# Five hand-written orders of one attention-and-feed-forward kernel, rearranged

## The chip, the cores and the metric

The kernel runs on one Trainium2 chip, on 8 cores, each with its own slice of the rows and no traffic between cores. A core has five engines that run side by side, each through its own list of instructions in order: TensorE (PE in the profile; PEld is its weight load), VectorE (DVE), ScalarE (ACT), GpSimd (POOL) and SyncE (SP, which here only issues DMAs). They meet at semaphores. The metric is device time in microseconds (us) of the slowest of the 8 cores.

## What is computed

```python
x = x + cross_attention(layernorm(x), ctx, mask, Wq, bq, Wk, bk, Wv, bv, Wo, bo)   # 77 keys
x = x + ffn(layernorm(x), w_fc, b_fc, w_proj, b_proj)

def block_quant(v, m_bits=3, bk=32):       # blocks of 32 along the last dim
    amax  = max(abs(vb)); e = floor(log2(amax)); scale = exp2(e - m_bits)
    return round(vb / scale) * scale
def ffn(x):                                # 512 -> 2048 -> 512
    h = gelu(block_quant(x) @ block_quant(w_fc).T + b_fc)
    return block_quant(h) @ block_quant(w_proj).T + b_proj
```

x is (4, 2048, 512) in float32, ctx (4, 77, 512). A core has 1024 rows: two groups of four tiles of 128 rows, numbered T = 0 to 7.

## The kernel before

**Loading and weights.** SP issues all loads. The two feed-forward weights come in eight blocks of 1 MB, ("wfc", 0..3) and ("wp", 0..3), into a ring of three buffers `w_in`. `load_weights(n)` waits from n = 3 on until the block three places earlier is through `quant_out`. The first block comes in four parts (`load_part`). `load_rows(g)` brings the 1 MB of x rows and the mask of group g. `load("wk")`, `("wq")`, `("wv")`, `("wo")` bring 1 MB attention weights each, `load("columns")` three tiny bias columns, on whose common semaphore the first `job_away("k", 0)` on ScalarE waits.

**Quantizing.** Each weight block takes `quant_max` on VectorE (L1006, L1013: the greatest of each 32), `w_scale` on GpSimd (L344 and L346, the rounding constant), then `quant_out` on VectorE: L1038 adds the constant and L1051 takes it off again. The normalized rows ("x", n), a pair of tiles each, go the same way (L999, `x_scale` L1021 on VectorE, L1038, L1051), and so do the hidden values: `hid_max(T)` L1058 on VectorE, `h_scales(T)` L357 and L359 on GpSimd, `hid_out(T)` L1067 on VectorE. `h_scales(T)` waits for the transpose of tile T-2.

**Turning.** Products need transposed operands. `turn(...)` on TensorE (L696) transposes half a block into one of two PSUM buffers and `turn_away(...)` on ScalarE (L490) copies it out. The hidden tiles 0 to 6 and weight block ("wp", 3) are turned by DMA instead (`flip(T)`, `wflip(3)`, issued by SP); tile 7 is turned on TensorE.

**Attention.** `job(...)` on TensorE computes transposed rows (`xT0`, `xT1`), keys, values and biases in four PSUM banks, `job_away` on ScalarE copies each out; `centre_keys` (L1089, VectorE) uses the last of the key products. `scores(g, ...)`, `scores_out(g)` and `exps(g)` make the probabilities, `probs_divided(g)` (GpSimd) scales them, `probs_turned(g)` and `probs_out(g)` turn them, `attn_seed(g, t)`, `attend(g, t)` and `attn_out(g, t)` give x after attention. `ready_bank(i, g)` primes a PSUM bank; for i = 1 it waits for `probs_out(g)`. `ln1_bn` (L1075), `ln1_aggr`, `rstd_1` and `ln2(n)` (L1125 to L1132), `rstd_2`, `ln2_shift`, `normalize(n)` are the row statistics and the normalization. `mask_bias(g)` on GpSimd (L366, L370) builds the additive mask; its second half waits for `key_bias` out of ScalarE.

**Feed-forward.** For each tile and half u: `seed(T, u)` (ACT L552) writes the bias into PSUM, `fc(T, u)` (PE L833) adds 8 products, `gelu(T, u)` (ACT L564) writes `hid`. `proj(T, quarters)` (PE L881) takes four products a quarter and one more for quarter 4; with the last, `projected(T)` (DVE L1145) adds the residue and `store(T)` on SP writes the row tile. `proj_seed(T)` (ACT L525) must come before `proj(T, 0)`, and from T = 2 on it waits for `projected(T-2)`. `block_sums` (PE L858) needs all eight `attn_out`. `warm(n)` and `ahead` are idle products into a bank that nobody reads, `prime()` zeroes the four job banks after the last job.

**Order.** Nothing is planned at run time: each engine's block ends in a list of such calls, written by hand, and that list is its order. The tables `UNITS` and `JOBS` give each turned unit and each job its number, by which the waits count and the buffers alternate.

Of the kernel before, what the change touches and what calls it, by code (L numbers as in the profile page):

```python
# [105 lines left out]
def xattn_ffn(nc, x, mask, ctxT, WkT, WqN, WvT, WoT, bq, bk, bv, bo, w_fc, b_fc, w_proj, b_proj, out):  # L106
    with ExitStack() as ctx:
# [335 lines left out]
        def _(act):  # L443
# [135 lines left out]
            job_away("k", 0)
            set_table(ACT.Exp)  # L580
            job_away("k", 1)
            turn_away("wfc", 1, 0)
            job_away("k", 2)
            job_away("k", 3)
# [691 lines left out]
```

How the kernel before makes its waits and increments, by code:

```python
def need(eng, semaphore, count):  # L90
    if count > 0:
        eng.wait_ge(semaphore, count)
# [143 lines left out]
            def load_weights(n):  # L237
                kind, u = W_JOBS[n]
                if n >= W_RING:
                    sp.wait_ge(q_added, PLACE[W_JOBS[n - W_RING]] + 1)
                sp.dma_start(w_in[:, n % W_RING, :].rearrange("p (r k) -> p r k", k=E),
                             (wfc_g if kind == "wfc" else wp_g)[u]).then_inc(w_loaded[n % W_RING], 16)
# [5 lines left out]
            def flip(n):  # L249
                sp.wait_ge(h_done, n + 1)
                need(sp, proj_done, n - HQT_RING + 1)
                sp.dma_start_transpose(hqT[:, n % HQT_RING, :, :], h_val[:, n % H_RING, :]).then_inc(flipped[n], 16)
# [1 line left out]
            def wflip(n):  # L255
                i = PLACE["wp", n]
                sp.wait_ge(q_done, i + 1)
                sp.dma_start_transpose(wpT[:, n * KC:(n + 1) * KC, :].rearrange("p c (r f) -> p (c r) f", f=P),
                                       q_val[:, i % Q_RING, :]).then_inc(w_flipped[n], 16)
# [1 line left out]
            def store(T):  # L261
                g, t = tile_of(T)
                sp.wait_ge(proj_out, T + 1)
                sp.dma_start(out_g[g][:, t, :], x1[g][:, t, :]).then_inc(stored[T % 2], 16)
# [26 lines left out]
            def last_stores():  # L291
                for s in stored:
                    sp.wait_ge(s, 16 * (ALL_TILES // 2))
# [68 lines left out]
            def mask_bias(g):  # L363
                pool.wait_ge(mask_loaded[g], 16)
                nc.gpsimd.tensor_scalar(mask_add[g].rearrange("p t k -> p (t k)"), mask_in[g][:, :],
```

## Time and profile before

| | before |
|---|---|
| time, median of 3 runs | 145.07 us (143.82 to 150.99) |
| the profiled execution's own time | 143.74 us |
| its span, slowest core (core 1) | 142.0 us |
| spans of all cores | 139.1 to 142.0 us |
| TensorE busy / VectorE busy / ScalarE busy | 126.0 / 116.4 / 83.3 us |
| DMA moved | 23.27 MB |

The span runs from the first to the last instruction of a core; the time of an execution has 1.74 us more around it. A busy share is no bound by itself: TensorE's 126 us include idle products. What bounds a stage is read from which engine has no idle time there and who waits for whom.

### The profile page before, as it was taken

How to read it: one execution, taken by the hardware profiler on the slowest of the kernel's cores; microseconds unless marked ns; L12 is line 12 of the kernel's file. 1: busy time of each engine (PE TensorE's matmuls, PEld its weight loads, DVE VectorE, ACT ScalarE, POOL GpSimd, SP SyncE). 2: the span in 40 equal slices, each digit the busy share in tenths (PEclk: the TensorE clock that was granted, in tenths of full speed). 3: DMA queues.
4: the chain of work that ended last, by engine and by line, in shares of the span. 5: the costliest groups of instructions: out<-in, count | busy, mean ns of one | idle time of the engine just before them, and what ended most of it. 6: DMA issues, size and time to landing. Idle time of an engine off the chain costs nothing.

```text
span 142.0 us, 2031 instructions; the slowest of 8 cores (139.1 to 142.0 us)
## 1 busy us (share of the span) xinstructions
PE 126.0 (89%) x750; PEld 72.9 (51%) x750; DVE 116.4 (82%) x135; ACT 83.3 (59%) x126; POOL 50.5 (36%) x56
## 2 busy tenths in 40 slices
PE   4999379899999999877699999999999999995990
PEld 1344169898995826753234444534544444443430
DVE  1349699788999899999999996999999999982021
ACT  3000019606059777989999999999798624116010
POOL 4030300785633402670695663039181233030000
PEclk9999987999999999999999999999999999999999
DMA  4999999999999995000000075500807758869212
GB/s 118 211 252 292 398 290 324 313 331 342 337 250 304 325 327 212 0 0 2 0 0 5 12 136 106 89 36 1 156 16 146 141 106 219 155 128 281 48 69 78
DMA packets 25073, 23.27 MB, mean 164 GB/s; under 512 B 18459, under 2 KB 18843, under 8 KB 24168
## 3 DMA queue, kind: packets, MB, share of 16 engines
q1 hardware_dynamic: 25064, 23.15, 59.6%
q8 instruction: 6, 0.10, 0.3%
q14 instruction: 3, 0.02, 0.1%
HBM read 16.63 MB, written 2.10 MB: 132 GB/s over the span
## 4 chain that ended last, share of the span: by engine, by line
DVE 29%; PE 23%; DMA 18%; ACT 15%; issue 9%; SPq 2%; POOL 1%; DVEq 0%; POOLq 0%
DMA xin<-in_x 10%; DMA hqT<-h_val 7%; DVE h_top L1058 6%; PE fc_ps L745 6%; DVE h_val L1067 6%; DVE q_raw L1038 4%; ACT fc_ps L552 4%; PE turn_ps L696 4%; ACT hid L564 3%; PE proj_ps L881 3%; PE fc_ps L733 3%; PE attn_ps L881 3%; DVE q_top L999 3%; PE attn_ps L765 2%; PE fc_ps L729 2%
## 5 line engine op out<-in xcount | busy, mean ns | idle before, releaser
L833 PE MATMUL fc_ps<-wfcT,xqT 128*128 128x512 bf16 x128 | 29.6, 379 | 2.5 <-ACT fc_ps L552 2.3
L833 PEld LDWEIGHTS fc_ps<-wfcT,xqT 128*128 128x128 bf16 x128 | 12.1, 98 | 19.1 <-issue 5.2
L490 ACT ACTIVATE wfcT<-turn_ps 128x1024 bf16<-128x1024 bf16 x8 | 8.0, 1017 | 23.5 <-PE turn_ps L696 23.5
L1038 DVE SCALAR_TENSOR_TENSOR q_raw<-w_in,q_mid 128x2048 bf16<-128x2048 f32 x8 | 18.3, 2288 | 4.0 <-POOL q_mid L346 4.0
L357 POOL TENSOR_SCALAR h_pow<-h_top 128x64 f32<-128x64 int16 x8 | 10.1, 1259 | 27.5 <-DMA hqT<-h_val 14.0
L564 ACT ACTIVATE hid<-fc_ps 128x1024 f32<-128x1024 f32 x16 | 16.3, 1017 | 4.4 <-PE fc_ps L833 4.4
L1067 DVE SCALAR_TENSOR_TENSOR h_val<-hid,h_val 128x2048 bf16<-128x2048 f32 (+1 forms) x9 | 18.3, 2045 | 0.2 <-POOL h_val L359 0.2
L1058 DVE TENSOR_REDUCE h_top<-hid 128x64 f32<-128x2048 f32 x8 | 18.2, 2276 | 0.0
L881 PE MATMUL proj_ps<-wpT,hqT 128*128 128x512 bf16 x68 | 15.8, 379 | 1.6 <-DMA hqT<-h_val 1.6
L784 PE MATMUL attn_ps<-identb 128*128 128x512 bf16 x58 | 15.4, 423 | 1.9 <-DVE identb L1155 1.9
L552 ACT ACTIVATE fc_ps<-bfc 128x1024 f32<-128x1024 f32 x16 | 16.4, 1028 | 0.3
L1013 DVE TENSOR_REDUCE q_top<-w_in 128x64 f32<-128x2048 f32 x7 | 15.9, 2278 | 0.6 <-DMA w_in<-in_w_fc 0.6
L344 POOL TENSOR_SCALAR q_pow<-q_top 128x64 f32<-128x64 int16 x8 | 7.5, 936 | 23.3 <-DVE q_top L1013 16.8
L881 PE MATMUL attn_ps<-wpT,hqT 128*128 128x512 bf16 x68 | 15.7, 379 | 0.0
L1051 DVE TENSOR_TENSOR q_val<-q_raw,q_mid 128x2048 bf16<-128x2048 bf16 (+1 forms) x12 | 13.0, 1086 | 0.4
L696 PE MATMUL turn_ps<-identb,q_val 128*128 128x128 bf16 x144 | 11.0, 229 | 0.5 <-DVE q_val L1051 0.5
L881 PEld LDWEIGHTS proj_ps<-wpT,hqT 128*128 128x128 bf16 x68 | 6.5, 98 | 9.3 <-issue 1.7
L696 PEld LDWEIGHTS turn_ps<-identb,q_val 128*128 128x128 bf16 x144 | 9.9, 105 | 2.5 <-issue 0.6
L784 PEld LDWEIGHTS attn_ps<-identb 128*128 128x128 bf16 x58 | 6.1, 109 | 9.5 <-issue 2.8
L881 PEld LDWEIGHTS attn_ps<-wpT,hqT 128*128 128x128 bf16 x68 | 6.5, 98 | 7.7
L1145 DVE SCALAR_TENSOR_TENSOR x<-proj_ps,bproj_rep 128x512 f32<-128x512 f32 x4 | 2.7, 686 | 7.5 <-PE proj_ps L881 7.5
L386 POOL TENSOR_TENSOR rstd<-var,consts 128x2 f32<-128x2 f32 x4 | 4.9, 1220 | 11.0 <-DVE var L1132 11.0
(91 smaller groups left out, 194.1 us busy)
## 6 DMA issues: line engine op xcount, KB each, us to landing
w_in<-in_w_proj SPq DMA_DIRECT2D x4, 1024.0 KB, 13.1
w_in<-in_w_fc SPq DMA_DIRECT2D x3, 1024.0 KB, 12.6
xin<-in_x SPq DMA_DIRECT2D x2, 1024.0 KB, 15.7
out<-x SPq DMA_DIRECT2D x8, 256.0 KB, 3.9
w_in<-in_w_fc SPq DMA_DIRECT2D x4, 256.0 KB, 4.5
hid<-in_WkT SPq DMA_DIRECT2D x1, 1024.0 KB, 17.2
x<-in_WqN SPq DMA_DIRECT2D x1, 1024.0 KB, 17.7
x<-in_WvT SPq DMA_DIRECT2D x1, 1024.0 KB, 16.8
```

Of the source, the lines that this page charges most:

```text
L357: nc.gpsimd.tensor_scalar(h_pow[:, n % 2, :], upper, FLOOR, WHOLE, ALU.add, ALU.add).then_inc(h_power, 1)
L552: nc.scalar.activation(fc_ps[u][:, :], bfc[:, u * HALF:(u + 1) * HALF], ACT.Copy, scale=1.0 / UNSCALE)\
L564: nc.scalar.activation(hid[T % HID_RING][:, u * HALF:(u + 1) * HALF], fc_ps[u][:, :], ACT.Gelu, scale=UNSCALE).then_inc(staged[u], 1)
L696: mm = nc.tensor.transpose(turn_ps[k % 2][:, j * P:(j + 1) * P], src[:, col:col + P], identb[:, :])
L784: return nc.tensor.matmul(bank[:, :], identb[:, :], identb[:, :].rearrange("p (o n) -> p o n", o=1).broadcast_to([P, E // P, P]), start=Tr ...
L833: mm = nc.tensor.matmul(fc_ps[u][:, j * E:(j + 1) * E], xqT[:, T, c, :], wfcT[:, c, cols], start=False, stop=(c == KC - 1), skip_group_che ...
L881: mm = nc.tensor.matmul(bank[:, :], hqT[:, T % HQT_RING, c, :], wpT[:, HC, :] if c == HC else wp_rows(c), start=False, stop=(c == HC), ski ...
L1013: nc.vector.tensor_reduce(q_top[:, slot, :], w_in[:, w % W_RING, :].rearrange("p (b j) -> p b j", j=BLK), AX.X, ALU.max, apply_absolute_va ...
L1038: nc.vector.scalar_tensor_tensor(out=q_raw[:, 0:blocks * BLK].rearrange("p (b j) -> p b j", j=BLK), in0=src, scalar=SHRINK, in1=mid[:, :, ...
L1051: nc.vector.tensor_tensor(q_val[:, slot, 0:blocks * BLK].rearrange(shape, j=BLK // 2, w=2), q_raw[:, 0:blocks * BLK].rearrange(shape, j=BL ...
L1058: nc.vector.tensor_reduce(h_top[:, n % 2, :], hid[n % HID_RING].rearrange("p (b j) -> p b j", j=BLK), AX.X, ALU.max, apply_absolute_value= ...
L1067: nc.vector.scalar_tensor_tensor(out=h_val[:, n % H_RING, b.start * BLK:b.stop * BLK].rearrange("p (b j) -> p b j", j=BLK), in0=hid[n % HI ...
```

## The change

No operation is added or taken away but for which idle products stand where (`warm(2)` between other work); only the places in the five lists and in two tables change. The diff, cut to what the text speaks of:

```diff
 UNITS: ... ("wp", 1, 0), ("x", 0, 0), ("wp", 1, 1), ("x", 1, 0) ...     # was ("wp",1,0), ("wp",1,1), ("x",0,0)
 JOBS: xT0 0, xT0 1, k 0, k 1, k 2, xT0 2, k 3, xT0 3, keys ...          # was xT0 0..3, k 0..3, keys
@@ sync
-            load("ctx")
             load_part(0)
 ...
             load_part(3)
+            load_rows(0)
             load_weights(1)
+            load("ctx")
+            load("wk")
             load_weights(2)
-            load_rows(0)
-            load("wk")
             load("columns")
 ...
             load_rows(1)
+            load("bfc")
             load_weights(6)
             load_weights(7)
-            load("bfc")
 ...
             flip(4)
+            flip(5)
             store(0)
             store(1)
-            flip(5)
+            store(2)
             flip(6)
-            store(2)
@@ gpsimd
+            mask_bias(0)
             rstd_1(0)
-            mask_bias(0)
 ...
             rstd_2(0)
+            mask_bias(1)
             rstd_2(1)
-            mask_bias(1)
             rstd_1(1)
@@ scalar
             normalize(0)
+            job_away("xT1", 0)
             job_away("xT1", 1)
             turn_away("wp", 1, 0)
 ...
             normalize(1)
-            turn_away("wp", 1, 1)
+            seed(0, 0)
             turn_away("x", 0, 0)
-            seed(0, 0)
             seed(0, 1)
             exps(1)
             gelu(0, 0)
             seed(1, 0)
+            attn_seed(1, 0)
             gelu(0, 1)
             probs_out(1)
+            turn_away("wp", 1, 1)
+            turn_away("x", 1, 0)
+            attn_seed(1, 1)
             seed(1, 1)
 ...
+            proj_seed(4)
+            gelu(7, 1)
+            proj_seed(5)
             gelu(7, 0)
-            gelu(7, 1)
-            proj_seed(4)
-            proj_seed(5)
@@ tensor
             probs_turned(1)
+            ready_bank(1, 1)
             fc(1, 0)
-            turn("x", 1, 0)
-            ready_bank(1, 1)
 ...
             fc(7, 0)
+            proj(2, 3)
+            proj(3, 0, 1, 2, 3)
+            proj(2, 4)
+            proj(3, 4)
             fc(7, 1)
-            proj(3, 0, 1, 2, 3, 4)
-            proj(4, 0, 1, 2, 3, 4)
-            proj(5, 0, 1, 2, 3, 4)
+            proj(4, 0, 1, 2, 3)
+            proj(5, 0, 1)
+            proj(4, 4)
+            proj(5, 2, 3, 4)
+            proj(6, 0, 1)
             turn("hid", 7, 0)
             turn("hid", 7, 1)
 ...
-            proj(7, 2, 3, 4)
+            proj(7, 0, 1, 2, 3, 4)
@@ vector
             quant_out("wfc", 0)
+            ln1_bn(0, 0)
             quant_max("wfc", 1)
+            ln1_bn(0, 1, 2, 3)
             quant_out("wfc", 1)
-            ln1_bn(0, 0, 1, 2, 3)
 ...
             quant_max("wp", 2)
             quant_max("wp", 3)
+            hid_max(0)
             quant_out("wp", 2)
-            hid_max(0)
+            ln2(2)
             quant_out("wp", 3)
-            ln2(2)
-            ln2(3)
             ln2_shift(2)
             hid_out(0)
+            ln2(3)
             quant_max("x", 2)
```

In the tail of VectorE's list `hid_out(2)` moves ahead of `quant_out("x", 3)`, `hid_max(3)` and `hid_max(4)` ahead of `projected(0)`, and `projected(2)` and `projected(3)` stand together behind `hid_out(5)`, with `hid_out(6)` and `hid_max(7)` behind them and `projected(4)` ahead of `hid_out(7)`. On TensorE the last list begins with `job("xT0", 0)`, `job("xT0", 1)` and the two turns of ("wfc", 0), and 20 of the idle products stand behind these and ahead of `job("k", 0)`; `scores(0)` stands ahead of the turns of ("wfc", 2), and `block_sums(0, 1)` behind `fc(2, 1)`.

## Rows read from the trace of the kernel before

**Rows 1.** The slowest core: span and mean granted TensorE clock.

```profile
core 1: 142.0 us, clock 0.988
```

**Rows 2.** Busy time in stretches: us, PE, PEld, DVE, ACT, POOL, PEclk, DMA, GB/s.

```profile
66.50:100.00 33.50, 31.29 (x159) 14.32 (x157) 32.06 (x35) 33.07 (x44) 18.67 (x14) 1.00 0.23 44
100.00:124.00 24.00, 24.00 (x119) 11.08 (x118) 24.00 (x15) 14.06 (x17) 6.69 (x8) 1.00 0.66 134
```

**Rows 3.** DMAs by stretch of issue: KB each, median us to landing.

```profile
w_in<-in_w_fc SPq DMA_DIRECT2D x1, 1024.0 KB, 8.7
...
w_in<-in_w_fc SPq DMA_DIRECT2D x2, 1024.0 KB, 10.7
...
w_in<-in_w_proj SPq DMA_DIRECT2D x1, 1024.0 KB, 14.2
```

**Rows 4.** SyncE in order of time: start us, us, instruction.

```profile
3.11 0.98 SPq L242 DMA_DIRECT2D w_in<-in_w_fc  x2
```

**Rows 5.** VectorE in the loading stage, in order of time; brackets: idle before.

```profile
13.75 2.28 DVE L1013 TENSOR_REDUCE q_top<-w_in 128x64 f32<-128x2048 f32 x1
17.31 2.29 DVE L1038 SCALAR_TENSOR_TENSOR q_raw<-w_in,q_mid 128x2048 bf16<-128x2048 f32 x1 [1.29 <-POOL q_mid L346]
...
20.78 2.46 DVE L1075 BATCH_NORM_STATS2 bn<-xin 128x6 f32<-128x512 f32 x4
...
30.91 2.29 DVE L1013 TENSOR_REDUCE q_top<-w_in 128x64 f32<-128x2048 f32 x1 [0.64 <-DMA w_in<-in_w_fc]
33.86 0.48 DVE L1089 TENSOR_TENSOR keysT<-keysT,fc_ps 128x308 f32<-128x308 f32 x1 [0.66 <-PE fc_ps L745]
```

**Rows 6.** GpSimd around the statistics and the scales, in order of time.

```profile
60.04 1.45 POOL L370 TENSOR_TENSOR mask_add<-mask_add,key_bias 128x308 f32<-128x308 f32 x1
...
69.00 0.44 POOL L344 TENSOR_SCALAR q_pow<-q_top 128x64 f32<-128x64 int16 x1
...
71.08 2.42 POOL L344 TENSOR_SCALAR q_pow<-q_top 128x64 f32<-128x64 int16 x1 [0.90 <-DVE q_top L1013]
```

**Rows 7.** ScalarE from the first seeds on, in order of time.

```profile
63.68 1.97 ACT L552 ACTIVATE fc_ps<-bfc 128x1024 f32<-128x1024 f32 x2
...
68.36 1.02 ACT L564 ACTIVATE hid<-fc_ps 128x1024 f32<-128x1024 f32 x1
...
72.71 0.59 ACT L509 ACTIVATE attn_ps<-xin 128x512 f32<-128x512 f32 x1
```

**Rows 8.** VectorE: quantizing the first and the third pair of tiles.

```profile
60.89 1.16 DVE L1051 TENSOR_TENSOR q_val<-q_raw,q_mid 128x1024 bf16<-128x1024 bf16 x1
...
86.84 1.25 DVE L999 TENSOR_REDUCE q_top<-xn 128x32 f32<-128x1056 f32 x1 [1.11 <-ACT xn L541]
```

**Rows 9.** TensorE in order of time, from `fc(2, 1)` to the end.

```profile
83.66 1.89 PE L833 MATMUL fc_ps<-wfcT,xqT 128*128 128x512 bf16 x8
...
113.59 3.62 PE L833 MATMUL fc_ps<-wfcT,xqT 128*128 128x512 bf16 x16
117.04 3.83 PE L881 MATMUL attn_ps<-wpT,hqT 128*128 128x512 bf16 x17
...
130.69 1.89 PE L881 MATMUL proj_ps<-wpT,hqT 128*128 128x512 bf16 x8 [1.59 <-DMA hqT<-h_val]
```

**Rows 10.** Transposing DMAs by stretch of issue: the usual one, and core 1's last.

```profile
hqT<-h_val SPq DMA_TRANSPOSE x1, 4.5
hqT<-h_val SPq DMA_TRANSPOSE x1, 6.1
```

**Rows 11.** TensorE's wait for x rows, and clock in 20 to 31 us (core 1, core 5).

```profile
18.81 1.09 PE L729 MATMUL fc_ps<-ident,xin 128*128 128x128 f32 x8 [3.36 <-DMA xin<-in_x]
20.00:31.00 11.00, 10.54 (x96) 10.35 (x93) 9.55 (x15) 6.20 (x12) 5.24 (x4) 0.85 0.99 318
18.18 1.09 PE L729 MATMUL fc_ps<-ident,xin 128*128 128x128 f32 x8 [2.35 <-DMA xin<-in_x]
20.00:31.00 11.00, 9.74 (x95) 9.39 (x92) 10.19 (x15) 6.02 (x13) 5.63 (x4) 1.00 1.03 336
```

More of the change, by code:

```diff
@@ L573, in _ @@
             turn_away("wfc", 0, 0)
+            job_away("xT0", 0)
+            set_table(ACT.Exp)
+            job_away("xT0", 1)
+            job_away("k", 0)
+            job_away("k", 1)
+            job_away("k", 2)
+            job_away("xT0", 2)
+            job_away("k", 3)
             turn_away("wfc", 0, 1)
-            job_away("xT0", 0)
-            job_away("xT0", 1)
-            job_away("xT0", 2)
+            turn_away("wfc", 1, 0)
             job_away("xT0", 3)
[L579 to L584, printed above, removed]
             job_away("keys", 0)
@@ L898, in _ @@
             turn("wfc", 0, 1)
-            job("xT0", 2)
-            job("xT0", 3)
-            turn("wfc", 1, 0)
+            warm(7)
+            warm(7)
+            warm(6)
             job("k", 0)
             job("k", 1)
-            turn("wfc", 1, 1)
             job("k", 2)
+            warm(2)
+            job("xT0", 2)
+            warm(2)
+            turn("wfc", 1, 0)
             job("k", 3)
+            warm(2)
+            job("xT0", 3)
+            warm(2)
             job("keys", 0)
@@ L909, in _ @@
             job("key_mean", 0)
-            warm(2)
+            turn("wfc", 1, 1)
+            scores(0, 0, 1, 2, 3)
             turn("wfc", 2, 0)
-            warm(2)
-            scores(0, 0, 1, 2, 3)
+            turn("wfc", 2, 1)
             job("v", 0)
-            turn("wfc", 2, 1)
             job("v", 1)
             job("v", 2)
-            ready_bank(0, 0)
             job("v", 3)
@@ L923, in _ @@
             turn("wp", 0, 0)
-            turn("wp", 0, 1)
+            ready_bank(0, 0)
             probs_turned(0)
-            job("xT1", 0)
-            job("xT1", 1)
-            job("xT1", 2)
+            ahead("xT1", 3, 5)
             ready_bank(1, 0)
@@ L932, in _ @@
             attend(0, 2)
+            turn("wp", 0, 1)
             attend(0, 3)
-            ahead("xT1", 3, 5)
-            scores(1, 0)
             turn("wp", 1, 0)
+            job("xT1", 0)
+            job("xT1", 1)
+            job("xT1", 2)
+            job("xT1", 3)
+            scores(1, 0, 1, 2)
+            prime()
+            scores(1, 3)
+            turn("x", 0, 0)
             turn("wp", 1, 1)
-            job("xT1", 3)
-            scores(1, 1, 2, 3)
-            turn("x", 0, 0)
-            prime()
             fc(0, 0)
@@ L1206, in _ @@
             hid_max(1)
+            hid_max(2)
+            hid_out(1)
             quant_max("x", 3)
[L1208 removed]
             x_scale(3)
[L1210 removed]
+            hid_out(2)
             quant_out("x", 3)
+            hid_max(3)
+            hid_max(4)
             projected(0)
[L1213 to L1215 removed]
+            hid_out(3)
             projected(1)
[L1217 removed]
+            hid_out(4)
             hid_max(5)
[L1219 to L1220 removed]
             hid_max(6)
             hid_out(5)
[L1223 removed]
+            projected(2)
             projected(3)
             hid_out(6)
+            hid_max(7)
             projected(4)
```

92 lines of the change are left out of this document (36 added, 56 removed).

## The prediction, made before the changed kernel was run

> **What bounds the kernel now.** I read the cores first: the slowest spans 142.0 us [rows 1] and by the table one core manages 139.1, so some of the time is luck of the transfers and not of the order. Next the stretches. While the weights come in, the DMA engines are busy all the time (share 0.99 between 20 and 31 us [rows 11]), and VectorE is nearly so; its short waits there name the one transfer that is late [rows 5]. Between 66.5 and 100 us ScalarE works 33.07 of 33.50 us and VectorE 32.06 [rows 2]: the order of ScalarE's list sets the pace. Between 100 and 124 us TensorE and VectorE have no idle time at all [rows 2]. At the end TensorE waits 1.59 us for the last transposing DMA [rows 9], which took 6.1 us where the others took 4.5 [rows 10]. So three things can be won: waits of VectorE while loading, a better order on ScalarE in the middle, and TensorE's waits in the tail. Work itself is neither added nor removed. All times below are of core 1.
>
> **Loading.** Block 1 was the second megabyte to be issued and landed at 3.11 + 8.7 = 11.8 us; block 2 was the third. The median of the two is 10.7, so block 2 took 12.7 from its issue at about 3.6 and landed at 16.3 [rows 3, 4]. VectorE wanted block 1 at 13.75 [rows 5]. After the change the rows come second and block 1 third, so I give it block 2's place: 16.3, or 2.5 us after it was wanted. Of that wait, `ln1_bn(0, 0)` covers 0.6 us (four took 2.46 [rows 5]). Then follow `quant_max` 2.2, three `ln1_bn` 1.8 (they cover the 1.29 us wait for GpSimd's scale [rows 5]) and `quant_out` 2.3 + 1.15: VectorE is through at 16.3 + 7.5 = 23.8. Block 2 now stands behind context and `wk`, 1.15 MB behind where the rows ended before (18.8), and 318 GB/s [rows 11] make 22.6 of it; it isn't waited for. Its `quant_max` 2.2, GpSimd's scale 1.3 with the aggregates under it, and `quant_out` 3.5 end at 30.8. Block 3 has the same megabytes in front of it in both kernels and was first touched at 30.91, after a wait of 0.64 [rows 5]. So everything rejoins there: the late block 1 costs 0.6 us, and these come out of that wait. Bounds: a gain of 0.6 is excluded by block 3's landing; if block 1 lands only when the rows did before (18.8 [rows 11]), the loss is 2.5.
>
> Behind it `centre_keys` waited 0.66 us for TensorE [rows 5]. Three key jobs now stand ahead of `xT0` 2 and 3 and the 20 idle products fill the wait for `wk`, so the keys are limited by `wq` alone (one more megabyte at that rate, 25.9): 3.6 us of keys and 0.9 each of two jobs end at about 31.8, ahead of VectorE's 33.2. The 0.66 goes; the next is `quant_max("wp", 0)`, whose block was issued at 19.6 and landed 14.2 later, at 33.8 [rows 3], so I take 0.5. `mask_bias(0)` ahead of `rstd_1(0)` costs nothing as long as `key_bias` is out by about 31.3: mask, sum and power are then done at 33.4, and block 3's scale, queued behind them, is wanted only at 36.
>
> **Middle.** `rstd_1(1)` now starts under `quant_out("x", 0)`. A scale on GpSimd takes 0.44 us alone and 2.42 when it starts with L1038 on VectorE [rows 6]: it waits that pass out. It then runs against L1051, which took 1.16 us where it met GpSimd's mask sum [rows 6, 8]. This costs between nothing and 0.9 us, the power's own time; I take 0.3, since the same pass was hit before too. The Trainium skill, "SBUF — State Buffer", section on the two sides of the memory, has VectorE and GpSimd take one shared port pair as an exclusive lock; by that rule the whole 0.9 would be paid in place of my 0.3, and the two rows agree with it in kind.
>
> ScalarE gains more: `seed(0, 0)` stood behind the copy of x and both seeds ran from 63.68 to 65.6 [rows 7]. Now one runs while TensorE turns x, so `exps(1)` waits only for VectorE's maxima, at 64.6. It takes 1.4, the table load 1.3, and the first gelu starts at 67.35 instead of 68.36 [rows 7]: 1.0 gained, with the 0.5 and the 0.3 in it. The price is on TensorE: `ready_bank(1, 1)` now stands ahead of `fc(1, 0)` and waits for `probs_out(1)`, which ScalarE reaches at about 71.1; TensorE idles some 2.6 us from 68.5. `gelu(1, 0)` isn't wanted before 74.3, so the wait is hidden.
>
> From 67.35 to the last `attn_out` ScalarE has 11 wide copies, seeds and gelus at 0.95 (two took 1.97 with the drain [rows 7]) and 9 short ones at 0.5 (0.59 with the drain [rows 7]): 14.9 us, so 82.2. On VectorE `hid_max(0)` finds its tile at 70.7, `quant_out("wp", 2)` ends at 76.5, and `ln2(2)` waits 0.8 us for the second `attn_out`, a new wait. In return the 1.11 us wait for `normalize(2)` goes [rows 8], as ScalarE does it at 84 while VectorE is busy until 85.8. Net, x is quantized 1.0 us earlier.
>
> **Tail.** TensorE does one product in 3.45 / 16 = 0.216 us [rows 9]. From `fc(3, 0)` on it has 10 `fc` of 1.72, 8 products of `block_sums`, two turns of 0.45, the last tile's turns 0.95 and 8 `proj` of 17 products, 3.67 each: 50.2 us. Before, `fc(2, 1)` started at 83.66 [rows 9] with 1.7 + 50.2 to go, which gives 135.6; it ended at 130.69 + 34 x 0.216 = 138.2 (with its last drain), so there were 2.6 us idle, 1.59 of them at the last transpose [rows 9]. After: the last `attn_out` at 82.2, `block_sums(0, 1)` 1.7, one turn 0.45, so `fc(3, 0)` can start at 84.3, with 50.2 to go and the same 1.0 of small waits: 135.5.
>
> The last transpose: `hid_out(6)` moves ahead of `hid_max(7)` and should end near 121.3; two stores and a third one are issued ahead of `flip(6)`, so it starts at about 122 and lands at 126.6 to 128.2 (4.5 to 6.1 [rows 10]); TensorE wants it at 127. So the 1.59 goes, or nearly. `flip(5)` no longer waits behind two stores.
>
> Sum on core 1: 135.5 against 138.2, 2.7 us, from the execution's own 143.74: 141.0. A transpose of 6.1 us can fall on any of eight cores, so I give back 0.5: **141.5 us**. The median of the runs shown, 145.07, lies 1.3 above the profiled execution; the range has to hold that too.
>
> **The rivals.**
>
> *The late block 1 is paid in full.* For it: the DMA engines have no idle time, so nothing can come early; against it: order in the queue has held from block to block. With block 1 at 18.8, VectorE reaches block 3 at 33.4 and the loss is 2.5; the other gains stay: 141.0 + 2.5 = 143.5. Chance 0.15.
>
> *The tail binds.* Now `gelu(7, 1)` and `gelu(7, 0)` stand behind `proj_seed(4)` and `proj_seed(5)`, which need `projected(2)` and `(3)`, which need tile 3's transpose and the hidden tile 5 through VectorE. By my count `gelu(7, 0)` ends at 122.0 and `hid_max(7)` is wanted at 121.6: no slack. From there `hid_max` 2.2, `projected(4)`, GpSimd 1.2, `hid_out(7)` 2.35, turn, 26 products: some 13 us. Each us that a transpose takes over 4.5 goes through; with 6.1 on those of tiles 3 and 6 the end is 137.5: 143.0. Chance 0.15.
>
> *The gains lie in waits that reappear elsewhere*, each list being full: 143.7. Chance 0.08.
>
> *Slower: TensorE's clock.* The new wait of `ready_bank(1, 1)` is the mechanism. On core 1 a wait of 3.36 us for the rows was followed by a mean clock of 0.85, on core 5 one of 2.35 by 1.00 [rows 11]: 2.4 GHz fell to 1.2 for part of it. Mine is 2.6, between them. A lowered clock doubles each product of attention and `fc`; every us at 1.2 GHz loses half a us of work, and about 1 us is slack. As long a loss as in rows 11 (0.15 of 11 us lost, 1.7) would cost 0.7; it decides against the change when TensorE stays at 1.2 GHz for over 7.5 us, and if it stays so from 71 to 85 us and a little beyond, the 7 us lost minus slack give 147. Chance 0.12. The Trainium skill, "TensorE: Matmul & The Clock Gate", Part 1, says that idling lowers the clock and that sustained work restores it; by that rule the loss would be the small one, about 141.7 in all, since ScalarE feeds TensorE without such a wait again, and both rows of the clock agree.
>
> **Numbers.** Forecast 0.50, with its own range of 139.5 to 143.0; rivals 0.15, 0.15, 0.08, 0.12. The range of 139.3 to 145.2 leaves out the slower case and a little on either side. A measurement here can tell about 2% from no change, that is a time under 142.2. Most of the forecast's half lies below it and some of the rivals' and of a gain of 2.7 us doesn't: faster 0.46, same 0.42, slower 0.12.
>
> **What would show it.** Loading: the wait of VectorE ahead of the second `quant_max` about 2 us, `quant_max("wfc", 3)` again at 31, `centre_keys` without a wait. Middle: first gelu at 67.4, TensorE idle 2.6 us around 70 with a clock of 1.0, VectorE waiting for an `attn_out` at 77 and no longer for `xn`. Tail: no wait of TensorE for the last transpose; VectorE waiting under 1 us ahead of `hid_max(7)`. I'm wrong if block 3 is reached after 32, if `gelu(7, 0)` ends after 124, or if the clock falls behind 71 us.

## The result, and the profile after

| | before | after |
|---|---|---|
| median of 20 runs beside each other | 145.06 us | 146.32 us |
| ratio after / before (95%) | | 1.0074 (1.0042 to 1.0105) |
| profiled execution, slowest core | 143.74 us, core 1 | 145.58 us, core 6 |
| spans of the eight cores | 139.1 to 142.0 us | 138.9 to 143.9 us |

Executions in which one die ran at a lower clock than the other are left out of the ratios, which leaves two for e4, three for e7 and four or more for every other kernel below, and the traces of e1, e3, e4, e6, e7, e8 and e11 come from such executions. The change makes the kernel 0.7% slower, which is certain in sign and less than 2%; 141.5 us had been forecast, a gain of 2.5%.

Cores of the changed kernel, the fastest and the slowest (compare [rows 1]):

```profile
core 4: 138.9 us, clock 1.000
...
core 6: 143.9 us, clock 0.988
```

Five microseconds lie between two cores with the same list. Core 4 is as fast as forecast (its last `projected` starts at 135.19), so the thing to find is what core 6 waits for. First the stretches of core 6, columns as in [rows 2]:

```profile
20.00:31.00 11.00, 10.24 (x87) 8.81 (x86) 10.16 (x12) 4.25 (x9) 4.46 (x3) 1.00 0.97 311
66.50:84.00 17.50, 14.63 (x78) 7.13 (x76) 16.54 (x17) 17.47 (x24) 8.89 (x8) 1.00 0.14 9
66.50:100.00 33.50, 28.00 (x137) 13.02 (x135) 32.33 (x34) 29.34 (x38) 13.65 (x13) 0.95 0.40 59
92.00:97.00 5.00, 4.82 (x15) 1.89 (x16) 4.97 (x5) 2.37 (x3) 2.97 (x2) 0.66 0.19 37
100.00:124.00 24.00, 24.00 (x119) 10.92 (x118) 19.92 (x13) 14.21 (x17) 8.20 (x8) 1.00 0.43 82
```

From 66.5 to 100 us ScalarE fell from 33.07 to 29.34 us of work and TensorE from 31.29 to 28.00 [rows 2]. The loss lies at the end of that stretch: up to 84 us ScalarE works 17.47 of 17.50 us and still sets the pace. From 92 to 97 us the granted clock of TensorE is 0.66, a mean of 2.4 and 1.2 GHz. From 100 to 124 us TensorE is full, as it was on core 1 before, but VectorE has 4 us of idle time where core 1 had none.

VectorE of core 6 in order of time (loading, then the third quantization of x, then the tail; in brackets the idle time before and what ended it), to be held against [rows 5] and [rows 8]:

```profile
15.43 2.29 DVE L1015 TENSOR_REDUCE q_top<-w_in 128x64 f32<-128x2048 f32 x1 [1.48 <-DMA w_in<-in_w_fc]
...
30.03 2.27 DVE L1015 TENSOR_REDUCE q_top<-w_in 128x64 f32<-128x2048 f32 x1
32.42 0.48 DVE L1091 TENSOR_TENSOR keysT<-keysT,fc_ps 128x308 f32<-128x308 f32 x1
...
84.83 1.25 DVE L1001 TENSOR_REDUCE q_top<-xn 128x32 f32<-128x1056 f32 x1
...
121.17 0.69 DVE L1147 SCALAR_TENSOR_TENSOR x<-proj_ps,bproj_rep 128x512 f32<-128x512 f32 x1 [2.64 <-PE proj_ps L881]
...
122.38 2.28 DVE L1069 SCALAR_TENSOR_TENSOR h_val<-hid,h_val 128x2048 bf16<-128x2048 f32 x1
125.66 2.29 DVE L1060 TENSOR_REDUCE h_top<-hid 128x64 f32<-128x2048 f32 x1 [1.00 <-ACT hid L564]
```

The first half of the change works. Block 1 comes late and costs a wait of 1.48 us; block 3 is reached without a wait, the keys and the third x too. In the kernel before, this same core 6 took the keys at 33.71 us and began to quantize x at 57.60 and the third pair at 86.70; now 32.42, 55.84 and 84.83. So at 85 us the changed kernel is 1.87 us ahead, and it ends 2.5 us behind (last `projected` at 140.24 after 137.73). The tail has lost 4.4 us on this core. TensorE of core 6, to be held against [rows 9]:

```profile
70.23 0.39 PE L784 MATMUL proj_ps<-identb 128*128 128x512 bf16 x1 [2.75 <-ACT probsT L501]
...
83.76 3.62 PE L833 MATMUL fc_ps<-wfcT,xqT 128*128 128x512 bf16 x16
...
92.18 4.44 PE L881 MATMUL proj_ps<-wpT,hqT 128*128 128x512 bf16 x12 [2.62 <-DMA hqT<-h_val]
...
117.30 3.62 PE L881 MATMUL attn_ps<-wpT,hqT 128*128 128x512 bf16 x16
120.75 0.38 PE L881 MATMUL proj_ps<-wpT,hqT 128*128 128x512 bf16 x1
...
131.75 1.89 PE L881 MATMUL proj_ps<-wpT,hqT 128*128 128x512 bf16 x8 [1.34 <-DMA hqT<-h_val]
```

`fc(3, 0)` starts at 83.76, where 84.3 was forecast. Then come three losses: 2.62 us of waiting for the first hidden tile's transpose; twelve products in 4.44 us, for which the same shape takes 2.76 elsewhere in this trace; and 1.34 us of waiting for the last transpose. The second follows from the first: the clock fell to 1.2 GHz right behind the wait, which is the 0.66 of the stretch from 92 to 97 us. The chain of work that ended last tells what stood ahead of both transposes (start us, us, what; SPq is SyncE's issuing):

```profile
81.00 1.40 SPq L258
...
82.44 1.70 SPq L288
...
84.18 7.86 DMA hqT<-h_val
...
92.18 4.44 PE proj_ps L881 x12
...
120.92 0.23 PE proj_ps L881
...
121.21 2.31 SPq L253
...
123.57 0.76 SPq L264
...
124.39 0.43 SPq L264
...
124.86 0.45 SPq L264
...
125.40 6.21 DMA hqT<-h_val
```

Ahead of `flip(0)` stand `wflip(3)` (L258) and the projection bias (L288), 256 KB, whose issue alone keeps SP for 1.70 us; the transpose then takes 7.86 us, where 4.5 was usual [rows 10]. In the tail, TensorE's single product at 120.92 is the fifth quarter of `proj(2)`. `flip(5)` (L253) reuses the buffer of tile 2 in the ring of three, so it waits for that product and is issued at 121.21, although its hidden tile was ready at 118.5. VectorE waits for the same product, 2.64 us ahead of `projected(2)`, so `hid_out(6)` starts only at 122.38 and ends at 124.66. Behind `flip(5)` come three stores, and then, at 125.40, `flip(6)`: 0.74 us after its own tile was ready.

By core, from the traces: TensorE's wait for `flip(0)` is 1.10 to 2.62 us on cores 2, 3, 5, 6 and 7 and none on 0, 1 and 4; the wait for `flip(6)` is 0.53 to 2.10 on all eight. In the kernel before, the wait for `flip(0)` was on no core, a wait for `flip(6)` on one; four others waited 1.23 to 1.62 us for an earlier transpose. On all eight cores of the changed kernel `flip(6)` is issued 0.7 to 0.8 us after its tile is ready and takes 5.2 to 6.9 us. `flip(5)` is 2.7 us late on core 6, 1.6 to 2.0 on the other four that waited for `flip(0)`, 0.6 on cores 0 and 1, and 0.1 on core 4: how late it is goes mostly by how late TensorE already is.

The median over the cores sorts it: the third quantization of x begins at 85.72 us in place of 86.67 (0.95 earlier), and from there to the last `projected` it takes 52.5 us in place of 51.0 (1.5 longer).

### The profile page after: what moved, and what is told of

The parts are those of the page before. It is cut to its first block, busy times and chain, and to the rows that moved or that the text cites. A ratio compares the mean times of both kernels' runs of the same rounds, so it can differ in the third digit from the quotient of the medians.

```text
span 143.9 us, 2031 instructions; the slowest of 8 cores (138.9 to 143.9 us)
## 1 busy us (share of the span) xinstructions
PE 126.7 (88%) x750; PEld 71.8 (50%) x750; DVE 116.6 (81%) x135; ACT 82.4 (57%) x126; POOL 48.2 (33%) x56
## 4 chain that ended last, share of the span: by engine, by line
PE 33%; DMA 21%; DVE 17%; SPq 12%; ACT 11%; issue 3%; POOL 1%
DMA x<-in_WqN 11%; DMA hqT<-h_val 10%; PE proj_ps L881 9%; PE fc_ps L833 8%; PE attn_ps L881 8%; DVE q_raw L1040 6%; DVE q_top L1015 3%; SPq L274 3%; ACT fc_ps L552 3%; PE fc_ps L733 3%; PE attn_ps L765 3%; DVE q_val L1053 3%; ACT hid L564 2%; SPq L253 2%; DVE bn L1127 1%
## 5 line engine op out<-in xcount | busy, mean ns | idle before, releaser
L881 PE MATMUL proj_ps<-wpT,hqT 128*128 128x512 bf16 x68 | 17.8, 409 | 4.0 <-DMA hqT<-h_val 4.0
L1040 DVE SCALAR_TENSOR_TENSOR q_raw<-w_in,q_mid 128x2048 bf16<-128x2048 f32 x8 | 18.3, 2288 | 2.8 <-POOL q_mid L346 2.8
L357 POOL TENSOR_SCALAR h_pow<-h_top 128x64 f32<-128x64 int16 x8 | 9.3, 1161 | 31.4 <-DVE h_top L1060 31.4
L784 PE MATMUL attn_ps<-identb 128*128 128x512 bf16 x58 | 16.5, 434 | 1.9 <-DVE identb L1157 1.9
L344 POOL TENSOR_SCALAR q_pow<-q_top 128x64 f32<-128x64 int16 x8 | 5.5, 692 | 22.4 <-DVE q_top L1015 16.5
L1053 DVE TENSOR_TENSOR q_val<-q_raw,q_mid 128x2048 bf16<-128x2048 bf16 (+1 forms) x12 | 12.7, 1057 | 0.4
L696 PEld LDWEIGHTS turn_ps<-identb,q_val 128*128 128x128 bf16 x144 | 9.1, 99 | 4.6 <-issue 1.8
L696 PE MATMUL turn_ps<-identb,q_val 128*128 128x128 bf16 x144 | 10.4, 219 | 1.1 <-DVE q_val L1053 1.1
```

The costliest lines, as they stand in the source:

```text
L357: nc.gpsimd.tensor_scalar(h_pow[:, n % 2, :], upper, FLOOR, WHOLE, ALU.add, ALU.add).then_inc(h_power, 1)
L696: mm = nc.tensor.transpose(turn_ps[k % 2][:, j * P:(j + 1) * P], src[:, col:col + P], identb[:, :])
L784: return nc.tensor.matmul(bank[:, :], identb[:, :], identb[:, :].rearrange("p (o n) -> p o n", o=1).broadcast_to([P, E // P, P]), start=Tr ...
L881: mm = nc.tensor.matmul(bank[:, :], hqT[:, T % HQT_RING, c, :], wpT[:, HC, :] if c == HC else wp_rows(c), start=False, stop=(c == HC), ski ...
L1040: nc.vector.scalar_tensor_tensor(out=q_raw[:, 0:blocks * BLK].rearrange("p (b j) -> p b j", j=BLK), in0=src, scalar=SHRINK, in1=mid[:, :, ...
L1053: nc.vector.tensor_tensor(q_val[:, slot, 0:blocks * BLK].rearrange(shape, j=BLK // 2, w=2), q_raw[:, 0:blocks * BLK].rearrange(shape, j=BL ...
```

## The experiments

The theory after the result: three things of the change eat a gain of about 2 us. *Bias*: the bias load ahead of `flip(0)`. *Ring and stores*: `flip(5)` waits for the last product of `proj(2)`, and `flip(6)` stands behind it and three stores. *Clock*: `ready_bank(1, 1)` ahead of `fc(1, 0)`. The rivals: the late block 1, the tail bound by ScalarE's gelus (the prediction's own), and transposes that are just slower by chance.

The cores counted are those on which TensorE waits half a microsecond or more.

| run | ratio to before (95%) | TensorE waits for `flip(0)` | for `flip(6)` |
|---|---|---|---|
| after | 1.0074 (1.0042 to 1.0105) | 5 cores | 8 cores |
| e1, bias early | 1.000 (0.994 to 1.006) | none | 6 cores |
| e9, bias behind | 0.9941 (0.9892 to 0.999) | none | 7 cores |
| e2, `flip(6)` first | 0.9885 (0.9805 to 0.9966) | 5 cores | none |
| e3, `proj(2)` whole | 0.9988 (0.9937 to 1.0039) | 2 cores | 2 cores |
| e4, e1 + e2 + e3 | 0.9871 (0.9785 to 0.9957) | none | none |
| e6, `ready_bank` behind | 1.0023 (0.9979 to 1.0066) | 6 cores | 4 cores |
| e5, e4 + e6 | 0.986 (0.9802 to 0.9919) | none | none |
| e7, new head, old tail | 0.9894 (0.9828 to 0.9961) | none | none |
| e8, old head, new tail | 1.0069 (1.0028 to 1.0111) | none | 4 cores |
| e11, e7 + e6 | 0.984 (0.977 to 0.9909) | none | 1 core |
| e10, only the loads | 1.0629 (1.0531 to 1.0726) | none | 1 core |
| e12, no idle products | 1.0312 (1.019 to 1.0435) | 5 cores | 5 cores |

### The bias load: e1 and e9

```diff
             load("bfc")
+            load("bias")
...
             wflip(3)
-            load("bias")
             flip(0)
```

> The changed kernel with the load of the last bias moved from just ahead of the first hidden tile's transpose to behind the first bias, among the weight loads. Theory A (the bias and the weight transpose in front of flip(0) make it land 7.9 us after its issue, for which TensorE waits 2.6 us at 89.6 us on the slowest core and 1.1 to 1.5 us on four others): flip(0) is issued 1.5 us earlier, lands in 4.5 to 5.5 us, TensorE has no wait ahead of proj(0), time 1.5 us below the changed kernel, ratio to before 0.997. Rival (the tail binds whatever comes before it): the wait at 90 us goes and the time does not, ratio 1.007.

The wait for `flip(0)` is gone on every core, and the ratio falls by 0.7%, hardly more than the two intervals allow. e9 keeps the bias beside it and only exchanges the two, so `wflip(3)` still stands next to `flip(0)`:

```diff
-            load("bias")
             flip(0)
+            load("bias")
```

> The changed kernel with the bias load behind flip(0) again, as in the kernel before, and nothing else. It tells the bias from the other suspect, the weight block's transpose 2 to 3 us ahead. If the bias is the cause, flip(0) is issued up to 1.7 us earlier and lands in under 5.5 us, as in the run with the bias among the weight loads, and TensorE does not wait for it over 0.5 us: ratio to before 1.000. If two transposes close together are the cause, it still takes 7 us or more and TensorE waits over 1 us: ratio 1.005.

DMAs around that place (KB each, median us from issue to landing), first of the changed kernel's core 6, issued from 78 to 90 us:

```profile
bproj_rep<-in_b_proj SPq DMA_DIRECT2D x1, 256.0 KB, 7.6
wpT<-q_val SPq DMA_TRANSPOSE x1, 5.3
hqT<-h_val SPq DMA_TRANSPOSE x1, 7.9
```

and of e9's core 7, from 78 to 95 us:

```profile
bproj_rep<-in_b_proj SPq DMA_DIRECT2D x1, 256.0 KB, 3.4
wpT<-q_val SPq DMA_TRANSPOSE x1, 5.7
hqT<-h_val SPq DMA_TRANSPOSE x1, 5.3
```

The other transpose takes about as long; only the one behind the bias is stretched. Over the eight cores `flip(0)` takes 5.3 to 7.9 us in the changed kernel, over 7.3 on the five that wait, and 4.7 to 5.4 in e9. The ratio falls by 1.3%. So it is the bias and not the neighbour, and not chance. Whether its bytes or its many small packets do it wasn't tried.

### The last transpose: e2 and e3

```diff
+            flip(6)
             store(0)
             store(1)
             store(2)
-            flip(6)
```

> The changed kernel with flip(6) issued ahead of the first three stores. Theory C (three stores in front hold the issue back by 0.8 us and stretch the landing from 4.5 to 6.2 us and more): flip(6) lands 2 us earlier, TensorE's wait of 1.1 to 2.1 us for it goes, ratio to before 0.998. Rival (flip(6) is late because hid_out(6) is late and two transposes follow each other closely): it still takes over 6 us, the wait stays within 0.5 us, ratio 1.005.

No core waits for `flip(6)` any more. TensorE of e2's core 7 at that place:

```profile
126.05 1.89 PE L881 MATMUL proj_ps<-wpT,hqT 128*128 128x512 bf16 x8
```

and, of e2's core 0, VectorE at `projected(2)` and TensorE where it takes up tile 6:

```profile
121.60 0.69 DVE L1147 SCALAR_TENSOR_TENSOR x<-proj_ps,bproj_rep 128x512 f32<-128x512 f32 x1 [2.64 <-PE proj_ps L881]
...
130.68 1.89 PE L881 MATMUL proj_ps<-wpT,hqT 128*128 128x512 bf16 x8
```

On core 0 the last product of `proj(2)` comes as late as on core 6 of the changed kernel: VectorE waits the same 2.64 us and `flip(5)` is 2.7 us late. Yet TensorE doesn't wait for `flip(6)`, which is now issued as soon as its tile is ready and takes 4.4 to 5.8 us over the eight cores. So the stores in front are what made TensorE wait for it; the lateness of `flip(5)` alone does not.

The ratio falls by 1.9%. That is more than the waits themselves, 1.4 us on the mean of the cores, or 1.0%; the interval reaches there. The waits for `flip(0)` remain, 1.36 to 3.14 us.

e3 takes the other cause of the late issue, the ring:

```diff
-            proj(2, 3)
-            proj(3, 0, 1, 2, 3)
-            proj(2, 4)
-            proj(3, 4)
+            proj(2, 3, 4)
+            proj(3, 0, 1, 2, 3, 4)
```

> The changed kernel with proj(2) and proj(3) whole and one after the other on TensorE. Theory B (flip(5) writes the transposed tile that proj(2) reads, and the last product of proj(2) stands behind the 16 of proj(3), so flip(5) is issued at 121 us instead of 118.5, and projected(2) and all behind it on VectorE wait 2.6 us): flip(5) is issued 2.5 us earlier, VectorE waits under 1 us for projected(2), hid_out(6) ends 2 us earlier and the wait for flip(6) shrinks by 1 to 1.5 us: ratio to before 0.999. Rival (TensorE's own work fills the tail and it is late for the wait at 90 us alone): VectorE's waits move, the time stays, ratio 1.006.

The waits for `flip(6)` remain on two cores (1.16 and 0.85 us), where all eight had one. `flip(5)` is issued as soon as its tile is ready, VectorE no longer waits for `projected(2)`, and `flip(6)` takes 4.7 to 6.4 us. Both edits attack the same wait, and either nearly ends it.

### All three, and the clock: e4, e6 and e5

> The changed kernel with the three edits together. If all three waits were what the first two thirds' gain went into, TensorE has no wait over 0.5 us behind 84 us and ends near 136 us on the slowest core: 3.5 to 4 us below the changed kernel, ratio to before 0.98. If a fourth thing binds (ScalarE's last gelu halves behind proj_seed(4) and (5)), it ends 1.5 to 2 us later and the ratio is 0.993.

e4 holds the edits of e1, e2 and e3. Behind 84 us TensorE has no such wait on any core, while VectorE still waits 1.17 to 1.39 us for a gelu ahead of `hid_max(7)`. That wait is real and TensorE doesn't feel it: the prediction's "tail binds" falls. The ratio, 0.9871, lies midway between the two that were named, 0.98 and 0.993, and two executions can't decide between them. What is left is the clock:

```diff
-            ready_bank(1, 1)
             fc(1, 0)
+            ready_bank(1, 1)
```

> The changed kernel with ready_bank(1, 1) behind fc(1, 0) alone. Theory D alone is 0.9 us on most cores, but hidden tile 0 is then ready earlier and its transpose follows the weight block's more closely, so TensorE waits longer for it: 0 to 0.8 us gained, ratio to before 1.003, mean clock 1.00 from 60 to 75 us, and waits ahead of proj(0) of 1.5 us or more on more cores. Rival (the clock is half of what is lost): ratio 0.998.

Stretch 60 to 75 us of core 0, columns as in [rows 2]: the kernel before, the changed one, and e6.

```profile
60.00:75.00 15.00, 11.36 (x65) 5.78 (x65) 14.86 (x17) 14.57 (x24) 9.11 (x8) 1.00 0.00 1
```

```profile
60.00:75.00 15.00, 11.58 (x66) 6.57 (x65) 12.72 (x15) 12.89 (x21) 5.41 (x8) 0.84 0.00 1
```

```profile
60.00:75.00 15.00, 12.06 (x73) 6.50 (x73) 14.27 (x16) 14.49 (x25) 7.00 (x9) 1.00 0.00 1
```

In the changed kernel the granted clock of this stretch is 0.84 to 0.89 on six of eight cores and 1.00 on cores 4 and 6. The price shows in the time from the first quantization of x to the third: 29.1 us on all cores before; 29.0 on the two cores whose clock stayed; 29.5 to 29.9 on five of the others and 31.5 on core 0. In e6 the clock is 1.00 and the time 29.0 us on all eight. So the idle time in front of `ready_bank(1, 1)` costs 0.5 to 0.9 us. Core 0's clock fell twice, the first time ahead of that idle time:

```profile
57.00:63.00 6.00, 6.00 (x43) 5.07 (x43) 4.58 (x14) 3.95 (x6) 1.92 (x1) 0.72 0.01 3
```

Such an early fall has its own price: on two cores of e11, where `ready_bank(1, 1)` stands behind `fc(1, 0)`, it is the only fall, and the time is 30.7 us.

But the time gained in e6 is mostly given back: hidden tile 0 is ready earlier, `flip(0)` isn't, and on six cores the waits for it are 1.75 to 3.26 us. The whole edit brings 0.5%, within its interval.

e5 has all four edits:

> The kernel with the three edits at the tail (bias among the weight loads, flip(6) ahead of the stores, proj(2) whole) and a fourth: ready_bank(1, 1) back behind fc(1, 0). Theory D (TensorE's idle 2.75 us ahead of ready_bank(1, 1) makes its clock fall on most cores between 70 and 75 us, and each of those quantizes the third pair of x rows 0.9 us later than the cores whose clock stayed): the mean clock from 60 to 75 us is 1.00 on every core, the third pair comes at 84.7 us on all, and the time falls another 0.8 us under the kernel with three edits: ratio to before 0.980. Rival (the clock costs nothing because ScalarE is full anyway): clock 1.00, ratio as before, 0.987.

Cores of e5, the fastest and the slowest, and TensorE of the fastest around 70 us:

```profile
core 6: 138.3 us, clock 0.998
core 7: 140.2 us, clock 0.985
```

```profile
68.05 1.89 PE L833 MATMUL fc_ps<-wfcT,xqT 128*128 128x512 bf16 x8 [0.90 <-ACT fc_ps L552]
69.90 0.39 PE L784 MATMUL proj_ps<-identb 128*128 128x512 bf16 x1
70.13 1.02 PE L801 MATMUL attn_ps<-vals,probsT 77*128 77x512 f32 x2
72.30 1.10 PE L801 MATMUL proj_ps<-vals,probsT 77*128 77x512 f32 x2 [1.15 <-ACT proj_ps L509]
```

The 2.75 us in one piece have become 0.90 and 1.15 with work between them. On seven cores the clock from 60 to 75 us is 1.00 and the time from the first quantization of x to the third 29.0 us; on core 7 the clock falls at 74.5 all the same, and the time is 29.5. Median 142.59 us, profiled execution 141.88, all spans within 2 us of each other: it beats both kernels, by 1.4% against the one before. That is the rival's figure (0.987) and not the theory's (0.980), so what the fourth edit adds to the time is not shown. On core 6 `fc(3, 0)` starts at 83.43 and the last `projected` at 134.68, that is 51.25 us, which is the prediction's sum for the tail (50.2 and 1.0 of small waits). The sum was right for a kernel without the two late transposes.

### Head and tail apart: e7, e8 and e11

In e7 each list, and the tables `UNITS` and `JOBS`, are the changed ones up to the point where the tail begins (`wflip(3)` on SP, `seed(4, 1)` on ScalarE, `proj(0, 0, 1, 2)` on TensorE, `hid_max(1)` on VectorE) and the one of before from there on. e8 is the reverse. On SP e7 looks like this against the changed kernel:

```diff
             wflip(3)
-            load("bias")
             flip(0)
+            load("bias")
...
             flip(4)
-            flip(5)
             store(0)
             store(1)
+            flip(5)
+            flip(6)
             store(2)
-            flip(6)
```

> The new order on all engines up to the quantizing of the third pair of x rows and seed(4, 1), and from there on every list as in the kernel before, the bias load behind flip(0) too. If the head is a gain and the tail the loss, the last projected() starts 1 us or more earlier than before on every core: ratio to before 0.989. If the head's gain is given back in any tail (a bound at the end that does not move with it), 1.00.

> The converse: the order of before up to the third pair of x rows and the new tail, the bias load ahead of flip(0) too. Hidden tile 0 comes 5.6 us after the weight block's transpose here, so the bias alone stands in flip(0)'s way, and TensorE does not wait for it. Left are the tail's own losses, flip(5) behind the last product of proj(2) and flip(6) behind three stores: 1 to 2 us more than before, ratio 1.010. If the tail is harmless with the old head, 1.00.

The head alone brings 1.1%, the tail alone costs 0.7%. Together they would give 0.996, and the kernel with both has 1.0074: 1.1% more than the parts, somewhat more than the three intervals, combined as independent, allow (some 0.85%). The traces show how. SP may issue the bias once `wflip(3)` is out, which needs block ("wp", 3) quantized, and has to be through when `hid_out(0)` ends. On core 6 before, these two ends are at 79.95 and 85.6 us, 5.6 apart; in the changed kernel at 80.97 and 83.24, 2.3 apart, and the issues of `wflip(3)` and bias take 3.1. In e8 the bias stands ahead of `flip(0)` too, but behind the old head, and no core waits. In e7 the head is new and the bias behind. Only both together make the wait. Where e8's 0.7% arises is less plain: `flip(5)` is 0.1 us late on all its cores, and what its trace shows is the wait for `flip(6)`, 1.4 to 1.7 us on three cores and 0.5 on a fourth.

e11 is e7 with `ready_bank(1, 1)` behind `fc(1, 0)`:

> The new head with ready_bank(1, 1) behind fc(1, 0), and the old tail. TensorE's clock stays at 1.00 from 60 to 75 us on all cores and the third pair of x rows comes at 84.9 us. If the old tail is as good as the mended new one, the ratio to before is 0.986; if interleaving the last products is worth something, the mended new tail stays 0.5 to 1 us ahead and this gives 0.992. The old tail ends 11.2 us or more behind hid_out(7), the mended one 9.4, but hid_out(7) itself comes 1 us earlier in the old.

0.984 against e5's 0.986: by their times the mended new tail and the old one can't be told apart, as each interval is 0.6 to 0.7% wide on either side. The traces, one of each, speak for the mended one. From the third quantization of x to the last `projected` the median core takes 49.8 us in e5, 51.0 in e11 and 51.0 in the kernel before, as five of e11's cores still wait 1.2 to 1.4 us for an earlier transpose. In e5 that is as much as its head gains, where the third quantization begins at 85.35 in place of 86.67.

### Where the head's gain comes from: e10 and e12

e10 takes the kernel before and puts in only the new order of the first loads:

```diff
-            load("ctx")
             load_part(0)
...
             load_part(3)
+            load_rows(0)
             load_weights(1)
+            load("ctx")
+            load("wk")
             load_weights(2)
-            load_rows(0)
-            load("wk")
             load("columns")
```

> The kernel before with the new order of the first loads alone (rows second, context and Wk ahead of weight block 2); no engine's list is moved. By the prediction's reckoning block 1 lands 3.5 us later than before (15.4 us instead of 11.8) and VectorE, which has nothing to put into that wait, loses 1.6 us of it, gets 0.6 back at block 3 and 0.6 at centre_keys: the first quant_max of x comes 0 to 0.5 us later than before, ratio 1.00. Rival (the early rows are what gained 1.7 us in the head by themselves): the first quant_max of x comes 1.7 us earlier, ratio 0.99.

I had expected nothing of it, and it costs 6.3%, the largest effect in this study. TensorE of e10's core 7, then its stretches, then VectorE:

```profile
23.51 1.03 PE L696 MATMUL turn_ps<-identb,q_val 128*128 128x128 bf16 x8 [6.00 <-DVE q_val L1051]
...
32.73 7.08 PE L733 MATMUL fc_ps<-kT,x 128*128 128x77 f32 x32 [0.46 <-issue]
```

```profile
20.00:31.00 11.00, 7.49 (x44) 7.49 (x44) 10.19 (x14) 2.10 (x6) 2.73 (x3) 0.60 1.01 335
31.00:45.00 14.00, 13.54 (x65) 12.67 (x65) 5.77 (x5) 1.94 (x5) 4.76 (x5) 0.50 1.00 313
```

```profile
16.32 2.29 DVE L1013 TENSOR_REDUCE q_top<-w_in 128x64 f32<-128x2048 f32 x1 [3.25 <-DMA w_in<-in_w_fc]
...
43.25 0.48 DVE L1089 TENSOR_TENSOR keysT<-keysT,fc_ps 128x308 f32<-128x308 f32 x1 [8.19 <-PE fc_ps L745]
```

In the old list of TensorE the turn of block 1 stands ahead of the keys. With block 1 at 16.3 us TensorE idles 6.00 us, its clock falls to 1.2 GHz and stays there beyond 45 us, and VectorE waits 8.19 us for the keys. x is first quantized at 66.8 to 68.5 us. The new order of the loads is worth something only together with TensorE's new list, in which the keys come first. The other half of that list is the 20 idle products. e12 is the changed kernel without these; it leaves nothing out of the result, as they go to a bank that nobody reads:

```diff
             turn("wfc", 0, 1)
-            warm(7)
-            warm(7)
-            warm(6)
             job("k", 0)
```

> The changed kernel without the 20 idle products that stand behind the turns of the first weight block; they write a bank that nobody reads, so no result changes. Theory E (the new load order holds only because these products keep TensorE at 2.4 GHz while it waits for Wk; with the loads moved alone it fell to 1.2 GHz from 23.5 to about 45 us, and centre_keys waited 8.2 us): TensorE idles 4.7 us ahead of job(k, 0), its clock is near 0.5 to 0.6 from 20 to 31 us, the key jobs take twice as long and VectorE waits 4 us or more for centre_keys: the first quant_max of x comes 4 us later than in the changed kernel, ratio to before 1.035. Rival (what mattered was the wait of the turns, and TensorE has slack here): clock lower, VectorE's wait under 1 us, ratio 1.01.

TensorE of e12's core 6, its stretch, and VectorE:

```profile
18.53 5.38 PE L745 MATMUL fc_ps<-ctx_in,hid 128*128 128x77 f32 x24 [4.24 <-DMA hid<-in_WkT]
```

```profile
20.00:31.00 11.00, 11.00 (x69) 9.55 (x68) 10.15 (x12) 4.00 (x8) 4.46 (x3) 0.70 0.96 312
```

```profile
34.64 0.47 DVE L1088 TENSOR_TENSOR keysT<-keysT,fc_ps 128x308 f32<-128x308 f32 x1 [2.06 <-PE fc_ps L745]
```

and the same products in the changed kernel:

```profile
18.97 2.87 PE L745 MATMUL fc_ps<-ctx_in,hid 128*128 128x77 f32 x24 [0.18 <-DMA hid<-in_WkT]
```

Without the idle products TensorE waits 4.24 us for `wk`, its clock is 0.70 and the key products take nearly twice as long; `centre_keys` waits 2.06 us, where I had expected some 4. The kernel is 2.4% slower than with them. In the kernel before, a wait of 3.36 us for the rows stood there with a clock of 0.85 [rows 11]; now it is 1.00 on all eight cores. That is part of the head's gain, and the cores tell how much: x is first quantized 1.6 to 3.2 us earlier on the five whose clock had fallen there before, and 0.5, 0.6 and 1.9 us earlier on the three whose clock had stayed at 1.00. The difference of the two means is 1 us; the rest, about as much, isn't traced to a single wait.

## Why the prediction was right in part, and where it failed

**Loading.** Block 1 was to be late and the loss to be swallowed at block 3: VectorE waits 1.48 us for block 1 and reaches block 3 without a wait, at 30.03. The 0.66 us of `centre_keys` are gone; the terms given for the keys, 25.9, 3.6 and twice 0.9, add up to 31.3 and not to 31.8, on which nothing hung. The term "so I take 0.5" was mis-sized: on core 6 it is 1.76 at the first quantization of x, 1.29 of it at the keys. I had seen the clock of 0.85 in [rows 11] and used it only to price a loss, not to ask what becomes of it when the idle products cover the wait. e10 and e12 show that the new order of the loads loses without these products; how much of the gain over the kernel before is the clock's, only the comparison of the cores above tells, some 1 us of 2 by my estimate where it had fallen.

**Middle.** `rstd_1(1)` under `quant_out("x", 0)` was to cost VectorE 0.3 us. It costs nothing: L1053 takes 0.69 us behind it, less than the 1.16 of [rows 8], and GpSimd pays with 1.92 us for 1.47 (the power in the kernel before, on core 1). The Trainium skill, "SBUF — State Buffer", section on the two sides of the memory, has VectorE and GpSimd lock each other out of a shared port pair, whichever starts first holding it. The trace agrees in that GpSimd, which started 0.17 us behind VectorE's L1040, was held up; that VectorE pays the whole, as I had worked out from that rule, is not what it shows. The first gelu starts at 66.15, 2.07 us earlier than on this core before, and the wait for `normalize(2)` is gone; `ln2(2)` waits 0.17 us, where 0.8 was said. But from the first to the third quantization of x only 0.1 us is won, where the sum had 0.5. On core 1, to which the sum refers, the third begins at 85.84, 1.0 us earlier as forecast, but by luck: the head gave 1.8 us there and not 0.5, and the fallen clock took 0.8 back.

**"TensorE idles some 2.6 us from 68.5 ... so the wait is hidden."** It idles 2.75 us, and the wait itself is hidden, but the clock isn't: six of eight cores fall to 0.84 to 0.89. This was the slower rival's mechanism; its size is that of the rival's small case (0.5 to 0.9 us where it is the only fall), not 7. The Trainium skill, "TensorE: Matmul & The Clock Gate", Part 1, has the clock fall with idling and come back with sustained work, and the trace agrees: on all six it is back at 0.98 or more between 75 and 90 us.

**"So `fc(3, 0)` can start at 84.3, with 50.2 to go and the same 1.0 of small waits: 135.5."** This step failed. The start was nearly right (83.76 on core 6, 85.29 on core 1 with its fallen clock) and so was the work (e5: 51.25 us from there). The 1.0 of small waits is what failed. The full change puts the bias ahead of `flip(0)`, and the prediction never costs that exchange. With only 2.3 us left between the last weight block and the first hidden tile, SP's queue became the limit: 2.62 us of waiting, and 1.69 more as the twelve products behind it took 4.44 us (2.75 in e5), most of them at 1.2 GHz. On core 1 TensorE didn't wait for `flip(0)`; there the last transpose alone cost 2.10 us, and the last `projected` starts at 138.35.

**"It starts at about 122 and lands at 126.6 to 128.2 ... So the 1.59 goes, or nearly"**, and **"`flip(5)` no longer waits behind two stores"**. Both failed. The 6.1 us of a transpose had been taken as chance, for one core in eight, at a price of 0.5; with three stores issued just ahead of it the last transpose takes 5.2 to 6.9 us on every core and TensorE waits 0.53 to 2.10 us. e2 shows this cause: with the stores behind it no core waits. `hid_out(6)` ends at 124.66 on core 6 and not near 121.3, for VectorE waits for the last product of `proj(2)`, which now stands behind 16 products of `proj(3)` on a TensorE that is already late. `flip(5)` waits for that product too, by the ring of three, and is issued 2.7 us after its tile is ready; but in e2 it is as late on two cores and TensorE waits there for neither. The wait for `flip(6)` is 1.34 us on core 6.

Sum for core 6, from the start of `fc(3, 0)`: 83.76 + 50.2 + 2.62 + 1.69 + 1.34 = 139.6; measured 140.24, which leaves 0.6 us of small waits where 1.0 was said.

**Rivals.** "Late block 1 in full": no, 1.48 us and regained. "The tail binds": the wait ahead of `hid_max(7)` is there (1.00 us), but in e4 TensorE doesn't feel it. "Gains reappear elsewhere" is the nearest in kind: they do, in e6 most visibly; it was given 0.08 and no place.

**Open.** e4 and e5 can't be told apart by their times; that the fourth edit helps there rests on the clock and on the 29.0 us. Nor can e5 and e11, so what the mended tail is worth rests on their traces. Which part of e2's 1.9% is more than its wait is open, and so is what sets off the fall of the clock, as it differs between cores with one list.

## What to carry to other kernels

When a producer is made earlier, look at what stands ahead of each of its transfers in the queue and at what frees the buffer the transfer writes: a small load in front of `flip(0)` cost nothing with 5.6 us for it, and a wait of up to 2.6 us with 2.3. In a ring it is the *last* product on the old buffer that counts, so cutting up a group of products can delay a transfer three tiles on (2.7 us here, though nothing waited for that one). Keep stores out of the way of a transfer that someone waits for. A wait of TensorE that is hidden by other work still has a price in its clock: break it up or fill it, and move loads only together with the list that consumes them.
